# Swin attention block on one core: score pairs formed across images, queries and keys through a device-memory scratch

## What was changed

- A score pair is the same window column in both images of the unit (`IMG = 2`), not two neighbouring windows of one image. Rows of the contraction are 2 images x 3 parts (Q low, high, high against K high, high, low) x 8 channels x 2 head groups = 96, so one matmul of 98 columns gives all three products for two heads of both images, and a pair takes three of them, in the scores and in the transposed scores alike. The loop body covers four units, with a ring of four Q and K tiles; one unit's Q and K are projected two steps ahead.
- Q and K are projected together as 96 rows (four matmuls of 392 columns for a unit, not eight), split into high and low by one ACT and one DVE instruction for each image, stored to a scratch in device memory, and loaded from it in runs of 49 fp16 values into zero-background tiles. The masked copies on ACT (`KAg`) and DVE (`QAg`) and the copies `KAh<-KA` and `Qh<-QAB` go.
- The transposed scores' bias takes one matmul: the low part of the table lies in rows 64 to 112 of `bt`, and the stationary tile `both` adds the two halves.
- P times V works on groups of two pairs, with as many matmuls as before. The maxima's scaling and the copy of their transpose move from DVE to ACT, the low part of the attention output from POOL to DVE, and the order of work within a step is another on each engine.

```diff
+IMG = 2
+PARTS = 3
+QK = 2 * HEADS * HD
+ROWS = IMG * PARTS * HD * G
+QUADS = PAIRS // 2
+RING = 4
...
-        bt_h = sba("bt_h", [AP_, 4, COLS], f16)
-        bt_l = sba("bt_l", [AP_, 4, COLS], f16)
+        bt = sba("bt", [AP_, 4, 2 * COLS], f16)
+        both = sba("both", [AP_, 2, GP], f16)
...
-        QAB = [sba(f"QAB{i}", [FULL, 2, UW, N], f16) for i in range(2)]
-        KA = [sba(f"KA{i}", [FULL, UW, N], f16) for i in range(2)]
-        KM = sba("KM", [FULL, UW, N], f16)
-        QAg = [sba(f"QAg{i}", [FULL, UW, G, GP], f16) for i in range(2)]
-        KAh = [sba(f"KAh{i}", [FULL, HP, UW, N], f16) for i in range(2)]
-        KAg = [sba(f"KAg{i}", [FULL, UW, G, GP], f16) for i in range(2)]
-        Qh = [sba(f"Qh{i}", [FULL, 2, HP, UW, N], f16) for i in range(2)]
+        QKt = sba("QKt", [QK, 2, IMG, HALF], f16)
+        scratch = nc.dram_tensor("qk_rows", (2, IMG, PARTS, QK, HALF), f16, kind="Internal").ap()
+        QM = [sba(f"QM{i}", [ROWS + IMG, HP * NWX, G, GP], f16) for i in range(RING)]
+        KS = [sba(f"KS{i}", [ROWS + IMG, HP * NWX, IMG, GP], f16) for i in range(RING)]
...
+                def load_blocks(u, b, upar):
+                    sp.wait_ge(s_stored, 16 * PARTS * done(u))
+                    rows = scratch[upar].rearrange("i b r n -> (i b r) n")
+                    q = rows.rearrange("(x y) n -> x (y n)", y=G * 2 * HP)
+                    for g in range(G):
+                        src = q[:, g * 2 * HP * HALF:(g * 2 + 1) * HP * HALF].rearrange("x (a n) -> x a n", n=N)
+                        sp.dma_start(QM[b][g:ROWS:G, :, g, 0:N], src).then_inc(s_qm[b], 16)
+                    k = rows.rearrange("(x y) n -> x (y n)", y=2 * HP)[:, HP * HALF:2 * HP * HALF]
+                    k = k.rearrange("x (a n) -> x a n", n=N)
+                    for i in range(IMG):
+                        at, low = i * ROWS // 2, G * HD
+                        sp.dma_start(KS[b][at:at + 2 * low, :, i, 0:N], k[at + low:at + 3 * low]).then_inc(s_ks[b], 16)
+                        sp.dma_start(KS[b][at + 2 * low:at + 3 * low, :, i, 0:N], k[at:at + low]).then_inc(s_ks[b], 16)
+
+                def load_values(u, upar):
...
+                def store_rows(u, b, upar):
...
+                    for level, part in ((0, 1), (0, 2), (1, 0)):
+                        if part == 1:
+                            sp.wait_ge(s_qkhigh, 2 * done(u))
+                        if part == 0:
+                            sp.wait_ge(s_qklow, 2 * done(u))
+                        sp.dma_start(scratch[upar, :, part, :, :].rearrange("i r n -> r i n"),
+                                     QKt[:, level, :, :]).then_inc(s_stored, 16)
+
+                if exists(t - 1):
+                    load_m_rows(t - 1, (ring - 1) % RING)
                 if exists(t + 1):
...
+                    load_blocks(t + 1, (ring + 1) % RING, new)
...
+                if exists(t + 2):
+                    store_rows(t + 2, ring, par)
...
-                    bias_pair(bank, bs_h, wrapped(u, late), p, True)
-                    for w in range(2):
-                        i = nc.tensor.matmul(bank[:, w * COLS:(w + 1) * COLS],
-                                             QAg[upar][:, 2 * p + w, :, :].rearrange("p g n -> p (g n)"),
-                                             KAh[upar][:, :, 2 * p + w, :], start=False, stop=True, skip_group_check=True)
+                    src = bs[:, kind_of(u, p), :].rearrange("p (s m) -> p s m", s=HP).unsqueeze(2).to_broadcast([AP_, HP, IMG, N])
+                    nc.tensor.matmul(bank[:, 0:2 * COLS].rearrange("p (s i m) -> p s i m", s=HP, i=IMG), idt[0:AP_, :], src,
+                                     start=True, stop=False, skip_group_check=True)
+                    for s in range(HP):
+                        i = nc.tensor.matmul(bank[:, s * 2 * N:(s + 1) * 2 * N].rearrange("p (i m) -> p i m", i=IMG),
+                                             QM[b][0:ROWS, s * NWX + p, :, :].rearrange("r g n -> r (g n)"),
+                                             KS[b][0:ROWS, s * NWX + p, :, 0:N], start=False, stop=True, skip_group_check=True)
                     i.then_inc(s_s, 1)
...
-                    bias_pair(bank, bt_h, wrapped(u, late), p, True)
-                    bias_pair(bank, bt_l, wrapped(u, late), p, False)
-                    for w in range(2):
-                        for level in range(2):
-                            i = nc.tensor.matmul(bank[:, w * COLS:(w + 1) * COLS],
-                                                 KAg[upar][:, 2 * p + w, :, :].rearrange("p g n -> p (g n)"),
-                                                 Qh[upar][:, level, :, 2 * p + w, :], start=False, stop=True, skip_group_check=True)
+                    nc.tensor.matmul(bank[:, 0:2 * COLS], both[:, :, :].rearrange("p i m -> p (i m)"), bt[:, kind_of(u, p), :],
+                                     start=True, stop=False, skip_group_check=True)
+                    for s in range(HP):
+                        i = nc.tensor.matmul(bank[:, s * 2 * N:(s + 1) * 2 * N].rearrange("p (g n) -> p g n", g=G),
+                                             KS[b][:, s * NWX + p, :, :].rearrange("r i m -> r (i m)"),
+                                             QM[b][:, s * NWX + p, :, 0:N], start=False, stop=True, skip_group_check=True)
                     i.then_inc(s_st, 1)
```

More of the change, by code:

```diff
@@ L55 @@
 WCOLS = WP + C
+XQK = 0
+XV = XQK + FULL
+XF1 = XV + C
+XF1B = XF1 + WF1B - WF1
+XP = XF1 + WP - WF1
+XCOLS = XP + C
 HTOK = 4 * PT
 GW = HTOK + FULL - PT
-WPS = WCOLS
 YW = C + 1
@@ L161, in swin_block_kernel @@
         s_xT = sem("xT_ready")
[L162 to L167, removed]
+        s_qkfull = sem("qk_projected")
+        s_qkhigh = sem("qk_high_ready")
+        s_qklow = sem("qk_low_ready")
+        s_stored = sem("qk_rows_stored")
+        s_qm = [sem(f"q_blocks_loaded{i}") for i in range(RING)]
+        s_ks = [sem(f"k_blocks_loaded{i}") for i in range(RING)]
+        s_krow = sem("constant_rows_ready")
+        s_krows = sem("constant_rows_copied")
+        s_zd = sem("blocks_cleared_by_vector")
+        s_zp = sem("blocks_cleared_by_gpsimd")
         s_vfull = sem("v_projected")
@@ L358, in swin_block_kernel @@
-        m16 = sba("m16", [AP_, FULL], f16)
[L359 to L363, removed]
+        bs = sba("bs", [AP_, 4, COLS], f16)
+        bt = sba("bt", [AP_, 4, 2 * COLS], f16)
+        both = sba("both", [AP_, 2, GP], f16)
+        xT = [sba(f"xT{i}", [HL, NWX, IMG, GP], f16) for i in range(2)]
@@ new lines, in swin_block_kernel @@
+        QKt = sba("QKt", [QK, 2, IMG, HALF], f16)
+        scratch = nc.dram_tensor("qk_rows", (2, IMG, PARTS, QK, HALF), f16, kind="Internal").ap()
+        QM = [sba(f"QM{i}", [ROWS + IMG, HP * NWX, G, GP], f16) for i in range(RING)]
+        KS = [sba(f"KS{i}", [ROWS + IMG, HP * NWX, IMG, GP], f16) for i in range(RING)]
+        Vn = sba("Vn", [FULL, 2, NWX * HEADS, CP], f16)
+        Vb = [sba(f"Vb{i}", [FULL, 2, IMG, NWX, HEADS, CP], f16) for i in range(2)]
+        rowmax = sba("rowmax", [AP_, NWX, HP * IMG], f32)
@@ L364, in swin_block_kernel @@
+        m16 = sba("m16", [AP_, FULL], f16)
+        mT = sba("mT", [MR, FULL], f16)
+        p32 = [sba(f"p32_{i}", [AP_, HEADS, 2, GP], f32) for i in range(QUADS)]
+        pl = [sba(f"pl{i}", [AP_, HEADS, 2, GP], f16) for i in range(QUADS)]
+        rsum = sba("rsum", [AP_, 2, 2 * HEADS, IMG], f32)
+        on = sba("on", [AP_, IMG, QUADS, C], f32)
         otok = sba("otok", [AP_, PAIRS, FULL], f16)
@@ L366, in swin_block_kernel, with p_high, kind_of, attention_phase @@
         xc2 = sba("xc2", [PT, CH, C], f32)
[L367 to L397, removed]
+        def p_high(q):
+            return p32[q][:, :, :, :].bitcast(bf16)[:, :, :, 1::2]
+        def kind_of(u, p):
+            return 2 * (isinstance(u, int) and u >= EDGE) + (p == PAIRS - 1)
+        def attention_phase(e, step, before):
+            for t in range(-3, LOOP):
+                if t in before:
+                    before[t]()
+                step(t, t % RING)
+            with e.Fori(LOOP, LOOP_END, RING) as i:
+                for k in range(RING):
+                    step(i + k, (LOOP + k) % RING)
+            for t in range(LOOP_END, UNITS + 4):
+                step(t, t % RING)
         block = actx.enter_context(nc.Block())
@@ L409, in _ @@
             load(1, 1)
-            for dst, src in ((rpb32[0:PT], rpb[0:PT]), (rpb32[PT:AP_], rpb[PT:AP_]), (mask32[0:PT], maskt[0:PT]),
-                             (mask32[PT:AP_], maskt[PT:AP_]), (w2f[:], w2), (b2t[:], b2)):
-                sp.dma_start(dst, src).then_inc(s_tabs, 16)
-            def step(t, par, late):
-                new = 1 - par
+            for half in range(2):
+                for lo, hi in ((0, PT), (PT, AP_)):
+                    sp.dma_start(mask32[lo:hi, half, :, :], maskt[lo:hi]).then_inc(s_tabs, 16)
@@ new lines, in _ @@
+            for lo, hi in ((0, PT), (PT, AP_)):
```

(179 more changed lines are left out.)

559 lines of the change are left out of this document (219 added, 340 removed).

## What the kernel has to compute

```python
xn = _ln(x, norm1_g, norm1_b)
xs = jnp.roll(xn, (-SS, -SS), axis=(1, 2))
xw = xs.reshape(B, H // WS, WS, W // WS, WS, C).transpose(0, 1, 3, 2, 4, 5).reshape(-1, N, C)
qkv = (xw @ qkv_w + qkv_b).reshape(-1, N, 3, NH, HD).transpose(2, 0, 3, 1, 4)
q, k, v = (qkv[0], qkv[1], qkv[2])
attn = jnp.einsum('bhnd,bhmd->bhnm', q * SCALE, k) + rpb[None]
attn = softmax(attn.reshape(B, NW, NH, N, N) + MASK[None, :, None])   # -100 across wrapped regions
out = jnp.einsum('bhnm,bhmd->bnhd', attn, v).reshape(-1, N, C) @ proj_w + proj_b
x1 = shortcut + roll_back(out)
return x1 + gelu(_ln(x1, norm2_g, norm2_b) @ fc1_w + fc1_b) @ fc2_w + fc2_b
```

## The kernel as it stood

| what | before |
|---|---|
| time, median of 3 (all three) | 1010.02 us (1005.5, 1010.02, 1012.46) |
| span of the profiled execution (its own time is not listed apart) | 1007.4 us |
| PE busy | 938.5 us, 93% |
| DVE busy | 899.8 us, 89% |
| ACT busy | 765.1 us, 76% |
| POOL busy | 788.0 us, 78% |
| DMA packets, HBM traffic | 139237, 10.48 MB read and 9.63 MB written |

### Profiler output for the unedited kernel

One profiled execution on the slowest core, in us unless ns is written; L12 is line 12 of the kernel. 1 busy time (PEld: TensorE's weight loads), 2 busy tenths in 40 slices (PEclk: granted clock), 3 DMA queues, 4 the chain that ended last, 5 costly groups with the idle time before them and its releaser, 6 DMA issues. The chain is left out here.

```text
span 1007.4 us, 45258 instructions
## 1 busy us (share of the span) xinstructions
PE 938.5 (93%) x16004; PEld 754.1 (75%) x16004; DVE 899.8 (89%) x2004; ACT 765.1 (76%) x1736; POOL 788.0 (78%) x984
## 2 busy tenths in 40 slices
PE   1489999999999999999999999999999589999998
PEld 0268888888888888888888888888888446666665
DVE  6768999999999999999999999999897579999997
ACT  1368888888888888888888888888887445555554
POOL 6358888888888888888888888888886677777772
PEclk9999999999999999999999999999999679999999
DMA  2023222222222222222222222222222035555555
GB/s 58 16 71 81 73 77 66 71 78 74 75 66 70 77 76 75 66 70 76 75 76 66 69 76 76 77 68 70 73 65 64 17 74 119 118 112 120 118 112 109
DMA packets 139237, 77.32 MB, mean 77 GB/s; under 512 B 105923, under 2 KB 138980, under 8 KB 139190
## 3 DMA queue, kind: packets, MB, share of 16 engines
q1 hardware_dynamic: 138870, 76.62, 31.5%
q10 hardware_dynamic: 320, 0.07, 0.0%
HBM read 10.48 MB, written 9.63 MB: 20 GB/s over the span
## 5 line engine op out<-in xcount | busy, mean ns | idle before, releaser
L464 POOL TENSOR_TENSOR pl<-p 113x294 f16<-113x294 f32 x512 | 348.5, 692 | 53.7 <-ACT p L561 42.6
L901 DVE TENSOR_REDUCE rowmax<-banks 113x12 f32<-113x588 f32 x256 | 192.7, 753 | 45.3 <-PE banks L716 44.8
L733 PE MATMUL banks<-Qh,KAg 128*128 128x147 f16 x2048 | 218.4, 228 | 0.0
L561 ACT ACTIVATE p<-banks 113x294 f32<-113x294 f32 x512 | 207.7, 419 | 12.1 <-PE banks L733 9.3
L733 PEld LDWEIGHTS banks<-Qh,KAg 128*128 128x128 f16 x2048 | 167.0, 97 | 31.4
L749 PE MATMUL banks<-Vb,p 113*128 113x36 f16 x3072 | 183.7, 180 | 0.9 <-POOL pl L464 0.9
L749 PE MATMUL banks<-Vb,pl 113*128 113x36 f16 x1536 | 169.2, 180 | 0.0
L749 PEld LDWEIGHTS banks<-Vb,p 113*128 113x128 bf16 x3072 | 161.9, 97 | 1.1 <-POOL pl L464 1.1
L701 PE MATMUL banks<-bs_h,idt 113*128 113x294 f16 x512 | 146.8, 294 | 10.4 <-DVE rowmax L901 2.4
L1130 ACT ACTIVATE gel<-banks 128x448 f32<-128x448 f32 (+1 forms) x192 | 90.9, 511 | 83.3 <-PE banks L1161 82.7
L701 PE MATMUL banks<-bt_h,idt 113*128 113x294 f16 x512 | 148.5, 290 | 3.4 <-DMA Qh<-mT 3.0
(11 more groups left out here) (151 smaller groups left out, 2705.2 us busy)
## 6 DMA issues: line engine op xcount, KB each, us to landing
Qh<-QAB SPq DMA_DIRECT2D x192, 98.0 KB, 2.2
Vb<-Vn SPq DMA_DIRECT2D x256, 54.0 KB, 2.0
xres<-in_x SPq DMA_DIRECT2D x64, 147.0 KB, 2.2
KAh<-KA SPq DMA_DIRECT2D x192, 49.0 KB, 1.9
out_y<-ybuf SPq DMA_DIRECT2D x64, 147.0 KB, 2.4
Qh<-mT SPq DMA_DIRECT2D x128, 4.6 KB, 2.2
hT_all<-htok_all SPq DMA_TRANSPOSE x48, 3.0
hT_all<-in_weights SPq DMA_DIRECT2D x1, 278.9 KB
```

Source lines behind the costliest of these rows:

```text
L464: nc.gpsimd.tensor_tensor(pl[p % 4][:, :, :, 0:N].rearrange("p a w n -> p (a w) n"), p32[p % 4][:, :, :, 0:N].rearrange("p a w n -> p (a w ...
L561: nc.scalar.activation(p32[p % 4][:, :, :, 0:N].rearrange("p a w n -> p w a n"), src, ACT.Exp, scale=1.0 / SB).then_inc(s_exp, 1)
L733: i = nc.tensor.matmul(bank[:, w * COLS:(w + 1) * COLS], KAg[upar][:, 2 * p + w, :, :].rearrange("p g n -> p (g n)"), Qh[upar][:, level, : ...
L901: nc.vector.tensor_reduce(rowmax[:, 2 * p:2 * p + 4, :].rearrange("p (k w) a -> p k (w a)", k=2), sc[0:AP_, :, 0:2 * COLS].rearrange("p k ...
```

## Forecast, written ahead of the run

GpSimd was to bound attention: 8.8 us plus about 0.9 us idle, 9.7 us a step, 1.6 us less over 64 units, 102 us. With the MLP unchanged, 1010 - 102 = 908, rounded to 905 us; range 850 to 1000.

## Measured

Run time went up by 13.6%.

| what | before | after |
|---|---|---|
| time, median | 1009.63 us (4 runs, 1005.5 to 1012.46) | 1147.06 us (4 runs, 1146.04 to 1147.22) |
| ratio | | 1.136, 95% interval 1.133 to 1.139: slower |
| profiled execution: time, span | (not listed), 1007.4 us | 1147.22 us, 1144.7 us |
| one step of the attention loop, from the starts of `rstd` on GpSimd | 11.47 us | 13.68 us |

The step comes from the 52 `rstd` of the trace between 103.9 and 688.8 us before, and the 44 between 111.4 and 699.5 us after. Over 64 units, 2.21 us a step is 141 us, so the loss of 137 us lies in the attention loop. The first product of the MLP phase (`gl<-gel`) starts 134 us later than before, and the MLP phase from its first to its last such product is 3 us longer (198.5 us, 195.3 before).

The account below looks back on a forecast made before the run.

Parts of the forecast that it names:

- TensorE no longer bounds: Attention phase: fewer bias, score and projection matmuls bring TensorE to an estimated 7 us or less a unit.
- What bounds next is GpSimd: Attention phase: GpSimd loses only 0.93 us of 9.7 a unit, keeps eight subtractions of 693 ns, leaving 8.8 us.
- the idle time that such a chain keeps: Attention step: about 0.9 us of idle time added to GpSimd's work, giving 9.7 us a step.
- the count of 85 subtractions: Attention phase before, 300 to 420 us: 85 subtractions into pl, eight a unit, make 10.6 units, 11.3 us a step.
- new orders of work: Attention phase: a smaller risk, VectorE and GpSimd both near 9 us with changed orders; no time given.
- The allowance for VectorE: Attention phase: VectorE sheds splits, masked Q copies and small maxima steps, takes GpSimd's subtraction: 10.4 to about 8.7 us a unit.
- The DMA as the strongest way to slower: Q and K block loads: 4,608 runs of 98 bytes a unit could need 12.8 us a unit, ending at about 1,105 us.
- the mean of 36.6 ns: DMA before the change: mean time per packet of 552 bytes; 98-byte packets should take well under it.

## Looking back

### Why the prediction was wrong

**Main cause of the measured outcome.** The change took enough work off TensorE that it no longer sets the pace, but its new order of work ties the engines into one serial loop a step, 13.68 us long where the step had been 11.47 us: row maxima on VectorE, the variance for the layer norm of a later unit on ScalarE, its factor `rstd` and the normalized x (`xn`) on GpSimd, then the high part of x on ScalarE and the low part on VectorE, and only behind the low part the next step's first row maximum. In it the low part of x, the same instruction as before, takes 1.70 us on VectorE instead of 0.59, beside three subtractions on GpSimd with no gap between them. With nothing changed but one wait that holds GpSimd's second and third subtraction back until that part is done, the kernel took 1060.5 us instead of 1147.1, which is 87 of the 137 us lost; with the low part put behind the first maximum 1055.1 us, and with the variance put earlier on ScalarE 1068.1 us. Behind the loop stands the DMA: with both of these moves the kernel took 1054.5 us, and with that and the loads of Q and K cut to a twenty-fourth 993.0 us, 1.8% under the 1008.9 us of before, though with part of the work left out.

**TensorE no longer bounds: right.** It was forecast at 7 us or less a unit. It is busy for 10.5 us a step (92.2 us in 8.8 steps), more than 3 us of them at half clock in the turn looked at. In the kernel with both moves and short loads it is busy at full clock for 9.4 us of a step of 11.17 (101 of 120 us) and still waits for others. The figure of 7 us is not borne out by these busy times; as a busy time also holds the pipeline time of matmuls, they do not refute it either.

**"What bounds next is GpSimd ... With the idle time that such a chain keeps, about 0.9 us, I take 9.7 us a step": this is the step that failed.** It took the largest sum of busy time on one engine and added a small allowance. (The step before, read as 11.3 us from the count of 85 subtractions, is 11.47 us by the starts of `rstd`; with it the same sum ends some 11 us lower, so this is not what failed.) The step was in fact set by the length of a chain across four engines in the new order, 13.68 us, in which GpSimd is busy for only 9.2 us (80.8 us in 8.8 steps). The prediction named new orders of work as a risk, called it one of the smaller ones and put no time to it. The new code has the variance behind the scaling of the maxima on ScalarE, and the low part of x ahead of the first maximum on VectorE, where it had stood ahead of the fourth. Following one turn through the new code would have shown that the last maximum of a step and the first of the next are tied by other work; it takes 5.6 us in the trace, 1.1 us of it the slow low part, which the order alone does not show. The rest of the turn, 8.1 us from the first to the end of the fourth maximum, no run took apart.

**The allowance for VectorE, 8.7 us, was too small as well.** It is busy 10.6 us a step, 1.1 of it the stall, which leaves 9.5. In the kernel with open loop and short loads the step was 11.17 us with VectorE busy 10.1 of it. So with the loop opened by the two moves and nearly without these loads 905 us was still not reached; 993 us was measured.

**The DMA as the strongest way to slower: slower came, but not from it.** The prediction gave "slower" a chance of 0.14, and at 12.8 us a unit expected some 1,105 us of it. 4,608 packets of 98 bytes a unit were counted right: cutting 23 of 24 took away 282,624 packets, 4,416 a unit. It was argued that they should take well under the mean of 36.6 ns. The 16 engines' busy time falls from 76.5% of 1144.7 us to 29.4% of 1140.2 us, which is 8,650 us of packet time or 30.6 ns a packet, 0.84 of the 36.6 ns of one of 552 bytes. But as long as the loop sets 13.68 us, this hides: with the loads cut short the kernel took 1143.0 us. It is the second limit, at a step of about 12.0 us. With both moves the change is 4.5% slower than before, and with these loads cut too it is 1.8% faster. That 12.8 us a unit had been named and 12.0 was found is partly luck. By its DMA share the changed kernel has 11.9 us of packet time a step on each of the 16 engines (0.87 of 13.68). At 30.6 ns a packet the loads are 8.8 us of it, where the forecast had 10.5, and the rest is 3.1 us, where it had 2.3: two errors that partly cancel. And part of the step of 12.0 us is order too: in one step of the kernel with both moves, the DMA was busy 0.04 and 0.02 of two successive microseconds (331 to 333 us).

**The low part of x and GpSimd.** The Trainium skill, "SBUF — State Buffer", section "Who interferes with whom", says that a VectorE instruction with two SBUF inputs contends with a GpSimd instruction that reads SBUF, and that the one that comes second blocks. The traces agree on the kind of instruction: the low part reads `xn` and `xtok`, both in SBUF, and GpSimd's subtractions read SBUF. They do not agree on how long and on which one. In the turn looked at the low part began at 347.69 us and took 1.72 us, beside three subtractions that filled GpSimd from 347.11 to 349.06 us without a gap. Alone it takes 0.50 to 0.59 us, so by this estimate it was held for some 1.1 to 1.2 us, which is about two of them and not one. With the variance put earlier it began at the same place, 0.59 us into three such subtractions (302.30 us against 301.71), took 0.51 us, and the three took 2.27 us instead of 1.95: there GpSimd, which had come first, was the one held. What decides between the two is open.

**The clock.** TensorE's half clock from 336.5 to 340 us of the changed kernel (granted clock 0.51, 1.00 in the stages around it) follows on its wait for the first maximum, in which it was busy for 0.22 of 1.90 us, and adds to the loop. From the bias matmul that follows the first maximum to the end of the output projection it takes 3.4 us there (336.48 to 339.89). The same matmuls at full clock, in the kernel with the variance early and the low part behind the first maximum, took 2.3 us (332.10 to 334.39). By this comparison about 1.1 us of the 13.68 is the clock's; no run held the clock apart.

### What to carry to other kernels

When a change takes work off the engine that sets the pace, the next bound need not be the next busiest engine; it can be the longest loop through the new order: write down, for one turn, which instruction of the next step each last instruction releases, and add their lengths. An instruction that normalizes data for three steps ahead has all the time in the world, unless it stands in some engine's order in front of work of the present step. And count small DMA packets by number, not bytes: they may hide at first and be the next limit.

### What the runs showed of the hardware that was not expected

- Holding GpSimd back for 0.5 us a step, behind the first of three subtractions that would have run without a gap, cut a VectorE instruction with two SBUF inputs from 1,701 to 505 ns and the whole kernel by 7.5%. Without such a gap either engine can be the one held: the VectorE instruction took 1.64 or 1.72 us in all nine steps from 300 to 420 us of the changed kernel, and 0.50 or 0.51 us in eight of ten with the variance put earlier, where the three subtractions took 2.2 to 2.3 us instead of 1.95.
- A packet of 98 bytes from device memory to SBUF took about 30.6 ns of a DMA engine, against a mean of 36.6 ns for packets of 552 bytes in the kernel before. The share of busy DMA time in short stages rose above 1 (1.45 from 336.5 to 338 us and 1.71 from 338 to 340 us of the changed kernel), and so did that of 120 us in the kernel with both moves (1.04), so that this share is not a measure of how full the engines are.
- The granted clock of TensorE fell to 0.51 after a stage in which it was busy for 0.22 of 1.90 us, and over the span it went roughly with the step: 0.888 at 13.68 us, 0.909 at 12.25, 0.913, 0.925 and 0.920 at 12.11, 12.03 and 12.00, 0.978 at 11.17 (0.986 before, at 11.47).
